# Unread products on TensorE in four places of a perceiver block (cross-attention, linear attention, mixture of experts)

**Profiler page.** The page is one execution under the profiler, slowest core; times in us unless marked ns, Lnnn a source line. Parts: engine busy times, 40 slices in busy tenths (PEclk is TensorE's granted clock), DMA queues, the critical chain, the costliest instruction groups (busy, mean ns, idle before and its releaser), DMA issues.

```text
span 743.5 us, 17973 instructions
## 1 busy us (share of the span) xinstructions
PE 709.4 (95%) x7468; PEld 535.8 (72%) x7468; DVE 547.6 (74%) x895; ACT 478.3 (64%) x727; POOL 320.1 (43%) x120
## 2 busy tenths in 40 slices
PE   3998999999999999999999999999989779999998
PEld 2587888888888888888888888878765547544443
DVE  6456878778777877878888787889788566864552
ACT  4537868977887897788789678878667703121220
POOL 2306545756754574475457447634144462100000
PEclk8999999999999999999999999999999789999999
DMA  8532373446237334523743542655434030103201
GB/s 322 157 72 69 82 227 90 107 103 185 68 86 227 93 93 107 174 69 82 229 93 82 142 137 69 142 141 153 112 97 115 15 114 1 57 1 114 88 25 56
DMA packets 40702, 81.70 MB, mean 110 GB/s; under 512 B 21545, under 2 KB 21673, under 8 KB 38833
## 3 DMA queue, kind: packets, MB, share of 16 engines
q1 hardware_dynamic: 40624, 80.61, 39.7%
HBM read 38.33 MB, written 1.05 MB: 53 GB/s over the span
## 4 chain that ended last, share of the span: by engine, by line
PE 87%; DVE 7%; ACT 2%; DMA 2%; issue 1%; SPq 1%; POOL 1%; DVEq 0%; POOLq 0%; ACTq 0%
PE banks L322 67%; PE banks L1099 6%; PE banks L1079 6%; PE banks L1114 2%; DVE probs L1360 2%; DVE tile_mx L1348 1%; PE banks L1087 1%; DMA kv_mem<-in_wq 1%; PE banks L538 1%; PE banks L1092 1%; PE banks L521 1%; PE banks L458 1%; DVE kv_mem L1341 1%; ACT probs L1241 1%; DVE kv_mem L306 1%
## 5 line engine op out<-in xcount | busy, mean ns | idle before, releaser
L1014 POOL TENSOR_TENSOR pp<-probs,pp 124x1664 f16<-124x1664 f32 x64 | 214.1, 3346 | 270.7 <-ACT pp L1237 270.7
L322 PE MATMUL banks<-wkv_hi,ctx_hi 128*124 128x256 f16 (+1 forms) x624 | 171.8, 275 | 0.0
L322 PE MATMUL banks<-wkv_hi,ctx_lo 128*124 128x256 f16 (+1 forms) x624 | 170.1, 273 | 0.0
L322 PE MATMUL banks<-wkv_lo,ctx_hi 128*124 128x256 f16 (+1 forms) x624 | 170.1, 273 | 0.0
L1348 DVE TENSOR_REDUCE tile_mx<-banks 124x128 f32<-124x1664 f32 x64 | 121.0, 1890 | 48.0 <-PE banks L1079 48.0
L322 PE MATMUL banks<-ctx_hi,wkv_hi 128*128 128x403 f16 x384 | 128.6, 335 | 0.0
L322 PE MATMUL banks<-ctx_hi,wkv_lo 128*128 128x403 f16 x384 | 128.4, 334 | 0.0
L322 PE MATMUL banks<-ctx_lo,wkv_hi 128*128 128x403 f16 x384 | 128.4, 334 | 0.0
L1360 DVE TENSOR_TENSOR probs<-banks,mx_row 124x1664 f32<-124x1664 f32 x64 | 120.2, 1877 | 2.0 <-ACT mx_row L1228 1.5
L1241 ACT ACTIVATE probs<-probs 124x1664 f32<-124x1664 f32 x64 | 101.8, 1591 | 21.8 <-DVE probs L1360 21.6
L1237 ACT CAST pp<-probs 124x1664 f16<-124x1664 f32 x64 | 100.9, 1577 | 0.0
(11 more groups left out here) (164 smaller groups left out, 1037.1 us busy)
## 6 DMA issues: line engine op xcount, KB each, us to landing
ctx_raw<-in_ctxt SPq DMA_DIRECT2D x24, 806.0 KB, 7.0
kv_mem<-kst SPq DMA_DIRECT2D x192, 100.8 KB, 2.2
kv_mem<-zt_hi SPq DMA_DIRECT2D x128, 100.8 KB, 2.2
ctx_raw<-in_we SPq DMA_DIRECT2D x8, 1024.0 KB, 4.8
kv_mem<-zt_lo SPq DMA_DIRECT2D x64, 100.8 KB, 2.2
q<-q_all SPq DMA_DIRECT2D x96, 16.0 KB, 1.9
xs<-in_x SPq DMA_DIRECT2D x4, 256.0 KB, 4.0
kv_mem<-in_wq SPq DMA_DIRECT2D x1, 1024.0 KB, 8.0
```

The lines of the kernel that those rows point to most:

```text
L322: mm = nc.tensor.matmul(dst, (lh, ll)[a], (rh, rl)[b], start=first and i == 0, stop=last and i == n - 1)
L1014: nc.gpsimd.tensor_tensor(p_lo, pair_of(n), p_hi, ALU.subtract).then_inc(p_lo_ok, 1)
```

**Starting point.**

| what | before |
|---|---|
| median of 3 runs | 745.53 us |
| the profiled execution: its own time, its span | 745.31 us, 743.5 us |
| busy: TensorE (PE), VectorE (DVE), ScalarE (ACT), GpSimd (POOL) | 709.4, 547.6, 478.3, 320.1 us |
| mean granted TensorE clock | 0.982 of full |
| chain that ended last, by engine | PE 87%, DVE 7%, ACT 2%, DMA 2% |
| PE waits for the first high halves of the query weights (L1114 from L943) | 4.0 us, once |
| PE waits for the low halves of the probabilities (L1099 from L1014) | 2.7 and 2.3 us, in the last batch's steps 6 and 7 |
| PE waits for the normalised rows of the tail (L458 from L306) | 4.8 us in two, the longest 4.1 us |

**Computes.**

```python
x = x + xattn(layernorm(x), ctx_768, ...)   # x: 8 x 64 x 512, context: 8 x 1601 x 384, 16 heads of 32, softmax
x = x + attn(layernorm(x), ...)             # linear attention, feature map elu + 1, 16 heads
x = x + ffn(layernorm(x), ...)              # 8 experts 512 x 512, the 2 best of each token, softmax of the two
# attn, with Q and K after the feature map:
KV = jnp.einsum('bshd,bshe->bhde', K, V)
Z = 1.0 / (jnp.einsum('bshd,bhd->bsh', Q, K.sum(axis=1)) + 1e-06)
out = jnp.einsum('bshd,bhde,bsh->bshe', Q, KV, Z).reshape(b, s, E) @ Wo.T + bo
```

**Modification.** A helper makes n products of 512 columns into a PSUM bank that the next real product overwrites. It is called for 9 products ahead of pv in steps 6 and 7 of the last batch, and for 16 between the transposes of tiles 2 and 3 in the tail. Ahead of the query products, 15 such products are written out. Each stands ahead of the wait, and nothing reads the banks before they are written anew.

```diff
@@ tail_tensor
             for t in (2, 3):
+                if t == 3:
+                    spin(banks[:, 0, :], 16)
                 pe.wait_ge(xn_ok, TT + t + 1)
                 rows_to_zt(t, banks[:, t, :]).then_inc(zt_full, 1)
             numerators(0)
@@ helpers
+        def spin(bank, n):
+
+            for _ in range(n):
+                nc.tensor.matmul(bank, q3[0:96, (B - 1) % 2, 0:2, :].rearrange("p h q -> p (h q)"),
+                                 q3[0:96, (B - 1) % 2, 0:8, :].rearrange("p h q -> p (h q)"), start=True, stop=True)
@@ the query products
+            pe.wait_ge(hi_ok, 1)
+            for _ in range(15):
+                nc.tensor.matmul(scores[:, 0, :], zt_hi[:, 0, 0:P], zt_hi[:, :, 0:P], start=True, stop=True)
             pe.wait_ge(w_hi_ok, 2)
             pe.wait_ge(hi_ok, TT)
             for c in range(KD):
@@ batch
                         if job[0] == "pv":
+                            if final and g >= NP - 2:
+                                spin(ring[:, n % RING, :], 9)
                             pe.wait_ge(p_hi_ok, i * NP + (g + 1))
                             pe.wait_ge(p_lo_ok, i * NP + (g + 1))
                             mm = pair_values(job[1], ring[:, n % RING, :])
```

**After the run.** New time over old: 0.9964, so close to no change.

The changed kernel takes 742.79 us (median of 20 executions, 739.11 to 746.5) against 745.17 us before (20 executions, 742.61 to 748.29): ratio 0.9964, 95% interval 0.9946 to 0.9982. That is 2.4 us less, where 6.2 were summed up and 5.9 forecast. The profiled execution took 741.15 us with a span of 739.4 us and a mean granted clock of 0.991 (before: 745.31, 743.5, 0.982).

What follows compares the result with a forecast made beforehand. TensorE was taken to bound most of the kernel, waiting in the serial start and tail. Gains of 1.9 + 1.5 + 2.8 = 6.2 us, rounded for the median's spread, gave 739.6 us, range 736.8 to 743.0.

Steps and rivals of the forecast that it cites:

- the tail's part: Around 606 us: low clock after the 4.06 us wait loses 3.4 us, some of it idle; 2.8 us counted as gain.
- within 0.5%: Whole kernel: time changed by no more than 0.5% either way, chance 0.18; faster by over 0.5% had 0.78.
- The clock falls in the waits: Serial start and tail: after TensorE's waits the clock drops to 1.2 GHz; filling them should keep it up, 6.2 us in sum.
- The start: From 12 to 24 us: half clock loses 3.4 us; GpSimd's low halves, ending at 26.90 us, let 1.9 us through.
- The serial stretch behind the last value product: From 590 to 600 us: half clock loses 2.4 us; nine unread products may not hold the clock, so 1.5 us counted.
- The value product of step 6: The pv of step 6 gains little, since ScalarE's exponentials hold the next step; no size given.
- The way to slower: Fills at half clock: sixteen overrun the tail's wait by 2.8 us, other places by 1 to 2 each; near 749 us.

**Why the prediction was right in direction and too large.**

**Main cause of what was measured.** Of the 6.2 us that were added up, the tail's part alone can be told from zero: with only its 16 unread products the kernel took 742.26 us against 745.67 (ratio 0.9959, 0.9935 to 0.9983), no less than the whole change gave (0.9964). What stayed out above all is the gain ahead of the last batch's last value product. The nine unread products there fill 2.1 us of a wait of 3.9 us; 1.8 us stay idle, the clock falls from 2.4 to 1.2 GHz, and the serial stretch behind (transposes, products of the linear attention, output weights) runs at half rate, 10.2 us of it in the profile. From the value product to the end of the output weights that profile has 14.20 us, the one before 13.35. With 16 products there instead of 9 the idle rest is 0.3 us, the stretch is at full clock and takes 10.58 us, and the kernel takes 739.89 us instead of 742.79. Without the start's and the tail's products, 9 there give 745.20 us and 16 give 741.61 (before: 745.67 and 745.31). With the nine products of the last two steps out, the kernel takes 742.70 us: they bring nothing that can be told from zero, though the intervals (0.9933 to 0.9994 without them, 0.9946 to 0.9982 with them) leave room for 1 to 2 us either way.

The outcome, 0.36% faster, is "within 0.5%", which had been given a chance of 0.18. That the time lies inside the range, 0.2 us below its upper end, is owed to the range's width and not to the sum.

**Step by step:**

- *The clock falls in the waits, and filling them brings time back.* Right where the fill reaches the end of the wait and TensorE sets the pace behind it. The half-clock time (time at 1.2 GHz, reckoned from the span and the mean granted clock) falls from 27.0 us per execution of the kernel before to 15.6, and the time by 2.4 us.
- *The start: 3.4 us lost, 1.9 come through, since GpSimd's low halves are ready at 26.9 us.* The query products did go from 6.52 to 3.62 us (which makes the loss 2.9 us and not 3.4), but the size was wrong: alone it took off 0.8 us by the ratio (0.9989, 0.9963 to 1.0015) and 1.2 to 1.4 by means and medians, none of it told from zero. The forecast took one execution for all. In that one the projections began at 28.81 us; in the three other profiles without a fill there they began at 27.67, 26.45 and 26.90 us, and in the four with it at 26.83, 26.50, 25.36 and 27.24. The means differ by 27.46 - 26.48 = 1.0 us. The time between GpSimd's end and the projections, which is all that a fill can give, was 1.9 us in the one profile and 1.2, 0.6 and 0.5 us in the other three. The fill also overruns its wait: in the changed kernel ScalarE has the weights' high halves at 14.26 + 1.06 = 15.32 us, and the query products begin at 16.16.
- *The serial stretch behind the last value product, 590 us in the profile before: 1.5 us out of 2.4, as nine products may not hold the clock.* This is the step that failed most: 0.1 us with the rest of the change, 0.3 to 0.5 alone. The doubt was right, but it took 0.9 us off the 2.4 and should have taken off nearly all. Its reason was wrong: I put it on the short products behind the wait, but those are the same with 16 products, when the clock holds (transposes 1.06 us instead of 1.94). What I missed is that the wait would grow. Filled, step 6 (the last but one) runs at full clock and TensorE is done earlier, while GpSimd's operation that ends the wait follows 7.34 us after the one of step 6, and 7.35 us in the kernel before. A wait that was 2.3 us in the profile before became 3.9 us. The loss there was also read too small: against 10.58 us at full clock the 13.35 us of the profile before are 2.8 us and not 2.4.
- *The value product of step 6, the last but one, gains little, since ScalarE holds the next step.* Right, as far as the runs show it: the nine at both steps take 27.0 - 23.0 = 4.0 us of half clock away and the mean time falls by 0.3 us, and the two value products start 7.35 us apart before and 7.33 us after, whatever the clock at step 6. So half-clock time is not lost time where another engine sets the pace.
- *The tail: 2.8 us, the 16 products fitting into the wait of 4.06 us.* Right: alone 742.26 us (ratio 0.9959, 0.9935 to 0.9983), 3.0 to 3.4 us by means and medians. The products lasted 3.62 us, 0.62 us stayed idle, and the numerators took 1.62 instead of 2.96 us.
- *The way to slower: fills at half clock that overrun their waits.* It shows at the start alone, where part of the 15 run at half clock: they lasted 3.40 to 4.55 us in four profiles. No run came out slower for it; what it took from the start's gain is not measured.

The three places measured alone add up to about 4 us and the change gave 2.4; with intervals of 1 to 2 us to either side, this difference is not settled. How often the clock falls behind the last value product without any fill there is open as well: of the four profiles without one, only that of the kernel before had the output weights at half clock. In the profile with only the tail filled TensorE had been idle for 2.13 us there, longer than the 1.8 us that the nine products leave, and the clock held. So the length of the idle rest alone does not decide it. That 16 products hold the clock where 9 do not is shown, with step 6 filled too; what else the fall depends on is not.

**What to carry to other kernels.**

A wait that is filled to keep the clock up has to be measured again after the other fills: what TensorE finds there depends on how early it now arrives, while the engine that ends the wait keeps its time. Fill it up to the end, and look at what stands behind it: half-clock time counts where TensorE's products are the chain, not where another engine sets the pace. A loss of clock that one profile shows is one draw; size it from several executions, or from the mean granted clock of many, and check the clock's reading against how long the products took.

**What was not expected of the hardware.**

The same program spreads by its clock. In the 20 executions of the changed kernel the five with a mean granted clock of 0.993 took 739.1 to 740.1 us, and the three with 0.984 took 746.0 to 746.5. The Trainium skill, page "TensorE: Matmul & The Clock Gate", section "What's actually happening", states that the clock gate's observation runs freely and does not start anew with a kernel, so that the point of transition varies from run to run. A spread of this kind is what that would give; no run here moved the program against the gate on purpose.

The granted clock shown for the start cannot be taken at its word. From 0 to 12 us it is 1.00 in the changed kernel, but eight transposes at 10.54 us took 2.10 us, 1.05 for four, and four of the same shape in the tail took 0.66 at full clock and 1.12 at half. So TensorE began at the lower level, before any fall was recorded. The same section of the Trainium skill says that "the default state is throttled, and activity releases the throttle", and these rows agree. Later at the start it is no surer: with only the tail filled the clock reads 1.00 from 12 to 24 us, but the 16 query products took 5.17 us, and 3.62 us at full clock.
